# Attention products as two 64-row halves side by side, with exponentials of 1024 columns and three rotating sets of two PSUM banks

## The edit

Each max tile and each score product now runs over 64 rows (two heads), in pairs, one on rows 0 to 63 and one on rows 64 to 127, into two banks. A query copy holds two slots instead of four; a copy is a multiplication with a mask of one column for each slot, by ScalarE's scale or GpSimd's scalar, over 128 partitions instead of four copies over 32. One exponential covers both banks of a score pair, and a plain maximum both banks of a tile pair. After the first six steps scores and tile pairs take turns on the same three sets of two banks. The tiles run ahead of the scores by up to ten steps. The diff, cut to its core (the mask is loaded with the late weights):

```diff
+HALVES = 2
+SLOTS_OF_HALF = GH // HALVES
+ROWS = P // HALVES
+STEPS = TPS
+TILE_PAIRS = SLABS_TILES // HALVES
+FIRST_PAIRS = 6
+LEAD = 10
+TURN_AT = {0: 3, 1: 2}
+TURN_LATER = 1
+RAW_STEPS = 6
 ACT_SUMS = 5
 SLOTS = 4
 DECAYS = 2
 LAST = NS * NG
+WS = LAST * STEPS
+PAIRS = LAST * TILE_PAIRS
...
+def pairs_before(w):
+    return min(w + LEAD, FIRST_PAIRS + 4 * (w + 1) // 3, PAIRS)
...
+def place_pairs():
+    singles, score_at, tile_banks, score_after, tile_after = (0, 1, 4), {}, {}, {}, {}
+    user = {b: (0, 0) for b in range(8)}
+    def take(banks, frees):
+        needs = [user[b] for b in banks]
+        for b in banks:
+            user[b] = frees
+        return max(t for t, _ in needs), max(e for _, e in needs)
+    def take_tiles(n, banks):
+        tile_banks[n] = banks
+        tile_after[n] = take(banks[:1], (tiles_freed(2 * n), 0)), take(banks[1:], (tiles_freed(2 * n + 1), 0))
+    def take_scores(w, bank):
+        score_at[w] = bank
+        score_after[w] = take((bank, bank + 1), (0, w + 1))
+    done, turn = 0, 0
+    for w in range(-1, WS):
+        if w >= 0:
+            take_scores(w, 2 if w < RAW_STEPS else turn % 3 * 2)
+            turn += w >= RAW_STEPS
+        ahead = FIRST_PAIRS if w < 0 else max(done, pairs_before(w))
+        for n in range(done, ahead):
+            if w < RAW_STEPS:
+                take_tiles(n, tuple(singles[(2 * n + k) % 3] for k in range(HALVES)))
+            else:
+                take_tiles(n, (turn % 3 * 2, turn % 3 * 2 + 1))
+                turn += 1
+        done = ahead
+    return score_at, score_after, tile_banks, tile_after
...
-        def tile_of(b):
-            return bank[(0, 1, 7)[b % 3]]
-        def score_of(u):
-            if u >= SIXTH:
-                return bank[(1, 7, 0, 3, 5, 2)[(u - SIXTH) % 6]]
-            return bank[(2, 3)[u % 2]] if u < THIRD else bank[(5, 2, 3)[(u - THIRD) % 3]]
-        def score_before(u):
-            if u >= SIXTH:
-                return u - 6
-            return u - 2 if u < THIRD else u - 3
+        def tile_of(t):
+            return bank[TILE_BANKS[t // HALVES][t % HALVES]]
+        def score_of(w, half):
+            return bank[SCORE_AT[w] + half]
...
-                def heads_of(g, done, before):
-                    for j in range(GH):
-                        rows = rows_of_head(j)
-                        pool.wait_ge(done, before + j)
-                        pool.tensor_copy(q_heads[rows, g, j], q_turned[rows, g]).then_inc(done, 1)
-                def plain_heads():
-                    pool.wait_ge(q_copied_s, 1)
-                    heads_of(1, q_heads_s, 0)
-                    pool.wait_ge(q_heads_s, GH)
                 def heads_less_top(G):
-                    pool.wait_ge(top_copied_s, G + 1)
-                    heads_of(G % NG, top_rows_s, G * GH)
-                    pool.wait_ge(top_rows_s, (G + 1) * GH)
+                    pool.wait_ge(top_copied_s, G)
+                    for slot in range(SLOTS_OF_HALF):
+                        pool.tensor_scalar(q_heads[:, G % NG, slot], q_turned[:, G % NG], mask[:, slot:slot + 1], None,
+                                           ALU.mult).then_inc(top_rows_s, 1)
...
+                def masked(rows, g, slot, source, done):
+                    act.activation(q_heads[rows, g, slot], source, ACT.Identity,
+                                   scale=mask[rows, slot:slot + 1]).then_inc(done, 1)
                 def first_heads():
-                    act.wait_ge(q_zeros_s, NG)
                     act.wait_ge(q_turned_s, 1)
-                    for j in range(2):
-                        rows = rows_of_head(j)
-                        act.activation(q_heads[rows, 0, j], score_ps[0][rows, 0:OWN], ACT.Copy).then_inc(first_act_s, 1)
-                def query_out():
-                    act.wait_ge(first_dve_s, 2)
-                    act.activation(q_turned[:, 1], score_ps[0][:, OWN:2 * OWN], ACT.Copy).then_inc(q_copied_s, 1)
-                def later_heads(g):
-                    act.wait_ge(q_turned_s, 2)
-                    for j in range(GH):
-                        rows = rows_of_head(j)
-                        act.activation(q_heads[rows, g, j], score_ps[1][rows, (g - 2) * OWN:(g - 1) * OWN],
-                                       ACT.Copy).then_inc(later_heads_s, 1)
+                    rows = rows_of_half(0)
+                    for slot in range(SLOTS_OF_HALF):
+                        masked(rows, 0, slot, score_ps[0][rows, 0:OWN], first_act_s)
...
+                def first_maxima():
+                    act.wait_ge(top_turned_s, 1)
+                    act.wait_ge(tile_free_s, SLABS_TILES)
+                    for slot in range(SLOTS_OF_HALF):
+                        masked(slice(0, P), 0, slot, mx_of(0), first_top_s)
                 def maxima(G):
                     act.wait_ge(top_turned_s, G + 1)
-                    if G == 1:
-                        act.wait_ge(q_heads_s, GH)
-                    elif G >= NG:
-                        act.wait_ge(top_rows_s, (G - NG + 1) * GH)
+                    if G > NG:
+                        act.wait_ge(top_rows_s, (G - NG) * SLOTS_OF_HALF)
                     act.activation(q_turned[:, G % NG], mx_of(G), ACT.Copy).then_inc(top_copied_s, 1)
-                def exp(u):
-                    w, pair = divmod(u, PAIR)
+                def exp(w):
                     if w >= SLOTS:
                         act.wait_ge(pv_s, w - SLOTS + 1)
-                    act.wait_ge(score_s, u + 1)
-                    act.activation(probs[:, w % SLOTS, 2 * pair:2 * pair + 2],
-                                   score_of(u).rearrange("p (j t) -> p j t", j=2), ACT.Exp).then_inc(exp_s, 1)
+                    act.wait_ge(score_s, w + 1)
+                    at = SCORE_AT[w] * BANK
+                    act.activation(probs[:, w % SLOTS], ps[:, at:at + HALVES * BANK].rearrange("p (j t) -> p j t", j=GH),
+                                   ACT.Exp).then_inc(exp_s, 1)
...
+                def pair_of_tiles(t):
+                    at, apart, bank_ = top_column(*tile_at(t)), SLOTS_OF_HALF * NI, TILE_BANKS[t // HALVES][0] * BANK
+                    dve.wait_ge(tile_s, t + HALVES)
+                    dve.tensor_reduce(top[:, at:at + apart + 1:apart],
+                                      ps[:, bank_:bank_ + HALVES * BANK].rearrange("p (h t) -> p h t", h=HALVES),
+                                      AX_X, ALU.max).then_inc(tile_free_s, 1)
...
-                def tile(b):
-                    G, r = divmod(b, SLABS_TILES)
-                    p, g = divmod(G, NG)
-                    j, i = divmod(r, NI)
-                    if r == 0:
-                        pe.wait_ge(rows_done_s[p], g + 1)
-                    if b == 0:
-                        pe.wait_ge(ffn1.silu_s, NS * N)
-                    if b < 2 * NI:
-                        pe.wait_ge(first_act_s, j + 1)
-                    elif G == 0:
-                        pe.wait_ge(first_dve_s, j - 1)
-                    elif G == 1:
-                        pe.wait_ge(q_heads_s, j + 1)
-                    elif p == 0:
-                        pe.wait_ge(later_heads_s, (g - 2) * GH + j + 1)
-                    if b >= 3:
-                        pe.wait_ge(tile_free_s, b - 2)
-                    at = key_column(1, 0, i) if p == 1 else OWN if i == 0 else 0
-                    pe.matmul(tile_of(b), q_heads[:, g, j, i * P:(i + 1) * P],
-                              k_rows[:, g, at:at + SLAB], start=True, stop=True).then_inc(tile_s, 1)
+                def tiles(n):
+                    for half in range(HALVES):
+                        t = HALVES * n + half
+                        G, _, slot, i = tile_at(t)
+                        p, g = divmod(G, NG)
+                        if t % SLABS_TILES == 0:
+                            pe.wait_ge(rows_done_s[p], g + 1)
+                        if t == 0:
+                            pe.wait_ge(ffn1.silu_s, NS * N)
+                        if G == 0:
+                            pe.wait_ge(first_act_s, slot + 1)
+                            pe.wait_ge(first_dve_s, 1)
+                        elif p == 0:
+                            pe.wait_ge(plain_s, (g - 1) * SLOTS_OF_HALF + slot + 1)
+                        freed, read = TILE_AFTER[n][half]
+                        if freed > 0:
+                            pe.wait_ge(tile_free_s, freed)
+                        if read > 0:
+                            pe.wait_ge(exp_s, read)
+                    for half in range(HALVES):
+                        t, rows = HALVES * n + half, rows_of_half(half)
+                        at = key_column(1, 0, i) if p == 1 else OWN if i == 0 else 0
+                        pe.matmul(tile_of(t), q_heads[rows, g, slot, i * P:(i + 1) * P],
+                                  k_rows[rows, g, at:at + SLAB], start=True, stop=True).then_inc(tile_s, 1)
...
-                def scores(u):
```

(144 more changed lines are left out.)

111 lines of the change are left out of this document (49 added, 62 removed).

## What the kernel has to compute

```python
def attention(x):                       # x: (2, 1024, 128), 16 heads of 8
    q, k, v = split(x @ W_qkv + b_qkv)
    alibi = minimum(idx[None, :] - idx[:, None], 0)
    scores = einsum("bhtd,bhsd->bhts", q, k) / sqrt(8) + slopes[:, None, None] * alibi
    y = einsum("bhts,bhsd->bhtd", softmax(scores), v)
    return y @ W_proj + b_proj

x = x + 0.5 * ffn(layernorm(x))         # ffn: 16 experts, top 2, and a shared one
x = x + attention(layernorm(x))
x = x + 0.5 * ffn(layernorm(x))
```

## The kernel as it stood

| | before |
|---|---|
| median of 3 runs | 156.54 us (156.31 to 157.22) |
| the profiled execution's span, slowest core | 154.4 us |
| spans of the eight cores | 151.7 to 154.4 us |
| busy: TensorE, VectorE, ScalarE, GpSimd | 91%, 69%, 58%, 57% of the span |
| stretch 102 to 108 us: busy | TensorE 6.00, VectorE 5.35, ScalarE 4.03, GpSimd 3.83 of 6.00 us |
| granted clock in that stretch | 1.00 |
| chain that ended last, by engine | TensorE 60%, VectorE 5%, ScalarE 4%, GpSimd 3% |

### Profiler output for the unedited kernel

One profiled execution on the slowest core, in us unless ns is written; L12 is line 12 of the kernel. 1 busy time (PEld: TensorE's weight loads), 2 busy tenths in 40 slices (PEclk: granted clock), 3 DMA queues, 4 the chain that ended last, 5 costly groups with the idle time before them and its releaser, 6 DMA issues.

```text
span 154.4 us, 2735 instructions; the slowest of 8 cores (151.7 to 154.4 us)
## 1 busy us (share of the span) xinstructions
PE 141.2 (91%) x850; PEld 92.0 (60%) x850; DVE 105.8 (69%) x299; ACT 89.2 (58%) x189; POOL 87.8 (57%) x144
## 2 busy tenths in 40 slices
PE   6768998999999999999798999999999998888981
PEld 2236764776775676855555756665555544667870
DVE  3248958689649567689994799989795314349861
ACT  3016397623842954495696557586866997124740
POOL 8153679859898367862965659874606330001760
PEclk9999999999999999999999999999999999999999
DMA  2899960000000026171020303000000000000000
GB/s 62 220 256 344 346 170 4 0 0 0 2 0 0 0 50 160 31 172 45 25 61 11 101 0 89 17 0 2 0 4 0 2 0 4 0 0 0 4 0 34
DMA packets 5661, 8.57 MB, mean 56 GB/s; under 512 B 816, under 2 KB 3312, under 8 KB 5520
## 3 DMA queue, kind: packets, MB, share of 16 engines
q1 hardware_dynamic: 5504, 8.33, 19.4%
q10 hardware_dynamic: 144, 0.08, 0.4%
HBM read 5.92 MB, written 0.13 MB: 39 GB/s over the span
## 4 chain that ended last, share of the span: by engine, by line
PE 60%; DVE 5%; ACT 4%; POOL 3%; issue 2%; POOLq 1%; DVEq 0%; ACTq 0%
PE psum L1385 10%; PE psum L1323 10%; PE psum L1139 9%; PE psum L1365 8%; PE psum L1201 6%; PE psum L1220 3%; PE psum L1361 2%; PE psum L1183 2%; PE psum L1397 2%; DVE hidden L947 1%; PE psum L1277 1%; PE psum L1335 1%; POOL rstd L507 1%; PE psum L1252 1%; POOL q_heads L535 1%
## 5 line engine op out<-in xcount | busy, mean ns | idle before, releaser
L766 ACT ACTIVATE probs<-psum 128x512 f32<-128x512 f32 x64 | 35.5, 603 | 14.5 <-PE psum L1365 8.2
L441 POOL TENSOR_TENSOR hidden_low<-hidden,hidden_high 128x512 fp32r<-128x512 f32 (+3 forms) x25 | 28.9, 1158 | 16.0 <-ACT hidden_high L712 15.8
L1323 PE MATMUL psum<-k_rows,q_heads 128*128 128x512 f32 x64 | 25.3, 415 | 0.1
L1000 DVE CUSTOM_DVE_ANT_0 silu<-psum,decay 128x512 f32<-128x512 f32 x32 | 20.3, 687 | 3.5 <-PE psum L1323 3.5
L535 POOL CAST q_heads<-q_turned 32x256 fp32r<-32x256 f32 x36 | 14.1, 393 | 14.8 <-ACT q_turned L759 12.4
L993 DVE TENSOR_REDUCE top<-psum 128x1 f32<-128x512 f32 x32 | 20.3, 681 | 3.0 <-PE psum L1323 2.8
L712 ACT ACTIVATE hidden_high<-hidden 128x512 fp32r<-128x512 f32 (+3 forms) x27 | 14.9, 556 | 11.9 <-DVE hidden L947 11.9
L1139 PE MATMUL psum<-xT_high,w_gate_up_high 128*128 128x512 f32 (+1 forms) x51 | 19.7, 386 | 0.6 <-DVE w_gate_up_low L421 0.4
L947 DVE TENSOR_TENSOR hidden<-gated,psum 128x512 f32<-128x512 f32 (+1 forms) x24 | 14.3, 598 | 8.3 <-PE psum L1183 6.5
L1365 PE MATMUL psum<-q_heads,k_rows 128*128 128x512 f32 x48 | 19.2, 438 | 0.0
L1139 PE MATMUL psum<-xT_low,w_gate_up_high 128*128 128x512 f32 (+1 forms) x51 | 18.2, 357 | 0.0
(11 more groups left out here) (136 smaller groups left out, 257.0 us busy)
## 6 DMA issues: line engine op xcount, KB each, us to landing
decay_exp<-in_decay_exp_dram SPq DMA_DIRECT2D x1, 1024.0 KB, 12.7
decay<-in_decay_dram SPq DMA_DIRECT2D x4, 256.0 KB, 7.1
raw_rows<-keys_high SPq DMA_DIRECT2D x8, 128.0 KB, 2.7
x<-in_x_dram SPq DMA_DIRECT2D x2, 256.0 KB, 7.2
probs<-in_down_dram SPq DMA_DIRECT2D x1, 512.0 KB, 6.4
probs<-in_gate_up_dram SPq DMA_DIRECT2D x1, 512.0 KB, 8.1
q_all<-in_q_all_dram SPq DMA_DIRECT2D x1, 512.0 KB, 8.7
raw_rows<-keys_low SPq DMA_DIRECT2D x4, 128.0 KB, 2.6
```

The costliest lines, as they stand in the source:

```text
L441: eng.tensor_tensor(hid_parts[1][n % RING][rows, 0:F.width], hid[n % HID][rows, 0:F.width], hid_parts[0][n % RING][rows, 0:F.width].bitcas ...
L766: act.activation(probs[:, w % SLOTS, 2 * pair:2 * pair + 2], score_of(u).rearrange("p (j t) -> p j t", j=2), ACT.Exp).then_inc(exp_s, 1)
L1000: dve.tensor_tensor_reduce(junk[:, b % 2], tile_of(b), table, 1.0, -3.0e38, ALU.add, ALU.max, top[:, b:b + 1]).then_inc(tile_free_s, 1)
L1323: pe.matmul(tile_of(b), q_heads[:, g, j, i * P:(i + 1) * P], k_rows[:, g, at:at + SLAB], start=True, stop=True).then_inc(tile_s, 1)
```

## Measured

Change in run time: +9.5%.

The changed kernel takes 171.53 us (median of 4 runs, 171.42 to 172.27) against 156.88 us for the kernel before beside it: a ratio of 1.095, 95% interval 1.092 to 1.098. It is slower by 14.7 us, and the forecast, 153.0 us in 149.5 to 157.0, was on the other side. A chip has a slower state in some executions, whatever the kernel (one of the kernel before took 169.1 us, with two cores at a clock of 0.83): every ratio here compares executions outside it, so it need not be the quotient of the medians beside it.

What follows compares the result with a forecast made beforehand. TensorE sets the pace before the change, VectorE after it. Half of 8 us before the last tile (4 us), and 0.5 us less a maximum's copy after it, were to give 153.0 us, range 149.5 to 157.0.

Steps and rivals of the forecast that it cites:

- Pairs run side by side: Tiles and score products: two 64-row products on separate row strips overlap, an assumption; half vanish, 13 us of TensorE work.
- Exponentials and maxima: An exponential of 1024 takes about 1.0 us instead of 1.2; 16 wider maxima replace 32, saving an estimated 1.6 us.
- The small net gain expected behind the last tile: After the last tile: ten exponential steps instead of nine, 0.5 us gained, less a maximum's copy.
- The sum before the last tile: Before the last tile: 6.3 us of VectorE's tile waits plus 1.6 us of maxima, 8 us at most; half given back, 4 us.
- Mask multiplies: First turn of maxima: fewer, wider mask multiplies shorten it by perhaps half a microsecond, counted against new waits.
- The shared rotation: Scores and tiles on three sets: 0.3 us in each of some 26 later turns, about 158.5 us; slower had chance 0.20.

## Afterwards

### Why the prediction was wrong

The prediction said that two products of 64 rows run side by side and halve the work of tiles and scores; that VectorE, which waited 6.3 us for tiles, then sets the pace; that half of 8 us comes back; and that the shared rotation of banks could at worst make 158.5 us. Measured: 171.5 us against 156.9.

The main cause of the 14.7 us is TensorE in the first half of the keys. It works in its own order, and there the maxima's turns (the products that turn them into rows for the query copies) and then the product of the second half's keys stand behind tile pairs that wait for VectorE to free a bank, and behind score pairs that wait for the exponential before. In that idling its clock falls to half, and the products that follow take up to twice as long (1.94 instead of 1.00 us for the value products of two steps). This stretch, from the first to the fourth group's maxima, grew from 21.6 to 34.0 us, 12.4 of the 15 us lost in the profile; TensorE stood 11.9 us in front of tile pairs in the whole attention, 7.3 us of it for VectorE in this stretch, where it had stood 0.1 us.

That the order costs time is shown from both sides: the changed kernel with its first three turns moved forward took 166.7 us, 4.8 us less; and the kernel before, with whole products, took 166.9 us (ratio 1.053, interval 1.049 to 1.058) when its tiles ran one to three further ahead of those turns, though 2.7 us of waiting there were for key rows, which the changed kernel does not show. A fourth bank for the tile pairs gave back as much as the turns, 4.7 us, and on top of them nothing that can be told, which fits one chain of waits that either edit shortens. That idling lets the clock fall is shown by filler products put into it: the clock was 0.976 instead of 0.938, and the time 169.5 us. That half clock costs time of its own is shown by cores that ran one program with fillers: on one die, those at a clock of 0.997 came 3.0 us earlier to the last query copies than those at 0.976; with the turns forward and fillers, those at 0.990 did the stretch in 27.8 us, those at 0.952 in 31.7 us.

How the 10 us that remain with the turns forward divide between waits and half clock stays open: no run held the clock without putting fillers into the chain. An estimate from those cores, 0.3 to 0.4 us for each us at half clock: the changed kernel's 21 us at half clock ((1 - 0.938) x 2 x 167) would be worth 6 to 8 of the 12.4 us, and with the turns forward 13 us would be worth 4 to 5 of the 6.4 us that the stretch still takes more. No run gave the scores of the first six steps a second set of banks, so that wait's share isn't shown either.

- *Pairs run side by side: right.* A pair took 0.28 us, one whole product 0.23 us before. The ground given for it, that one value product lasts 0.385 us and sixteen take 1.00 us, does not carry it, since whole products follow each other faster than they last too (415 ns and 0.23 us); at 0.23 us for 512 columns, sixteen of 256 columns one after another would be about 1.8 us, and that does.
- *Exponentials and maxima: right.* 1025 ns for 1024 columns (forecast 1.0 us), and 1223 ns for a wide maximum instead of two of 681 ns. The small net gain expected behind the last tile did not show: from the last maxima to the end it took 36.1 us in both kernels.
- *The sum before the last tile, 6.3 + 1.6 us less half of it: the step that failed.* It took TensorE's saved work for time and its prices (0.23 us a product, 1.00 us for the value products of two steps) for fixed. It counted matmuls and not where they stand: the change issues 12, 22 and 30 tiles ahead of the first three turns where 11, 19 and 28 stood, most of them on three banks as before. With three banks, 8 + 3 and 16 + 3 tiles can be issued once VectorE has read the 8 or 16 up to the turn's own group; behind 12 or 22 a turn waits until VectorE has read tiles of the next group. VectorE's waits for tiles grew from 6.3 to 14.8 us, its wait for the second keys from 1.1 to 7.3 us. And the prices doubled: value products 1.94 us, keys 2.07 us at a granted clock of 0.50. The Trainium skill, "TensorE: Matmul & The Clock Gate", section "HAM oscillation — how this bites in real kernels", tells of work shorter than the waits between it, after which the clock is at its lower level again. The changed kernel's first fall agrees in that a wait goes before it: TensorE waited 2.27 us until 74.43 us, and the clock was 0.81 from 75 to 76 us and 0.50 from 76 to 79 us.
- *Mask multiplies shorten the first turn by half a microsecond: right for the copies, of no use in the time.* From ScalarE's copy of the first maxima to the last query copy it took 2.20 us before (72.29 to 74.49 us) and 0.84 us now (75.93 to 76.77 us), but the turn came 3.4 us later, behind the sixth pair. In the later turns GpSimd's two multiplications over 128 partitions take 1.84 us, its four copies over 32 took 1.76 us.
- *The shared rotation, 0.3 us a turn, as the way to a slower end: right in side and mechanism, wrong in place and size.* The stage in which scores and tiles share three sets lost about 2.3 us; two steps took 3.58 us instead of 3.36, and tile pairs waited 4.4 us in all for exponentials. How much of the 2.3 us that wait makes is open: the run that moved the value products out of its chain moved the turns back as well, and took 28.4 instead of 27.6 us from the fourth to the last maxima. The large loss lies in the first six steps, where the tiles have three single banks and the scores one set.
- *Its sums.* The terms named add up to about 152.4 us (156.5 - 4 - 0.5 + 0.4), not 153.0; and 26 turns of 0.3 us put on 153.0 would be 160.8 us, not 158.5. Neither reaches 171.5 us.

### What to carry to other kernels

When an engine that works strictly in order gets half its work, read where each instruction that others wait for stands in that order, and what waits ahead of it, before counting what is saved; a run-ahead that was tuned for single buffers isn't the same when buffers go in pairs. Where TensorE is the bound at a clock of 1.00, saved work is idle time, and idle time can cost the clock: put the price at half clock among the rivals. VectorE, which reads the tiles, kept 20.8 and 19.5 us for its two kinds of them (20.3 and 20.3 before). The Trainium skill, "TensorEngine Tiling (Array Packing)", under "PSUM Bottleneck", says that tiling speeds TensorE up and not the reading of PSUM; the trace agrees.

### What the runs showed of the hardware that was not expected

- The granted clock fell without any long pause. In the run with turns and keys forward and four banks, TensorE of core 5 was busy 0.95 of 2.00 us from 72 to 74 us and 1.66 of 2.00 us from 74 to 76 us, its longest wait in these 4 us was 0.66 us, and the clock was 0.87 from 74 to 76 us and 0.50 from 76 to 84 us, even while TensorE was busy 2.00 of 2.00 us.
- Cores that run one program fall at different times: in the changed kernel's profile the mean clock went from 0.914 to 0.958, and those two cores took 67.8 and 64.1 us from the first maxima to the last query copies.
- GpSimd's multiplication by a column of one scalar for each partition took 931 ns for 128x256, its copy 393 ns for 32x256 into the same type.
